# Splitting a projection on TensorE by channel blocks over the first states of a pair in a selective scan

**Profiler page.** One profiled execution on the slowest core, in us unless ns is written; L12 is line 12 of the kernel. 1 busy time (PEld: TensorE's weight loads), 2 busy tenths in 40 slices (PEclk: granted clock), 3 DMA queues, 4 the chain that ended last, 5 costly groups with the idle time before them and its releaser, 6 DMA issues. The chain is left out here.

```text
span 24171.0 us, 265157 instructions
## 1 busy us (share of the span) xinstructions
PE 18292.5 (76%) x76616; PEld 9520.5 (39%) x76616; DVE 20943.5 (87%) x23970; ACT 10983.1 (45%) x21369; POOL 12364.5 (51%) x8381
## 2 busy tenths in 40 slices
PE   4999999989777777767777776777767677777777
PEld 2666666655433333323333332333333233332345
DVE  6777777756899999989999998999999899999966
ACT  1333333321255555555555554555555455555533
POOL 1121211121066666666666666666666666666632
PEclk9999999999888887878888887878888788888889
DMA  4100101056622222234343433222222333434367
GB/s 108 29 25 25 29 25 29 23 170 179 161 63 69 61 71 69 63 69 81 72 82 72 84 72 82 75 84 76 83 87 73 80 74 78 79 74 83 72 180 209
DMA packets 1862621, 1945.97 MB, mean 81 GB/s; under 512 B 1378876, under 2 KB 1700478, under 8 KB 1811072
## 3 DMA queue, kind: packets, MB, share of 16 engines
q1 hardware_dynamic: 1836800, 1819.19, 31.4%
q0 software_dynamic: 24576, 113.27, 1.2%
HBM read 1412.67 MB, written 519.64 MB: 80 GB/s over the span
## 5 line engine op out<-in xcount | busy, mean ns | idle before, releaser
L1778 POOL TENSOR_TENSOR prod<-state,cb 128x1152 f32<-128x1152 f32 x3072 | 7768.1, 2529 | 5424.2 <-DVE state L1852 5294.1
L1584 PE MATMUL ybank<-prod,ident 128*128 128x384 f32 x18432 | 8674.7, 620 | 609.4 <-DVE yt L1863 599.8
L1852 DVE TENSOR_TENSOR_SCAN state<-decay,carry,drive_b 128x1154 f32<-128x1154 f32 x3072 | 8031.1, 2614 | 237.9 <-DVE drive_b L1836 202.6
L1584 PEld LDWEIGHTS ybank<-prod,ident 128*128 128x128 f32 x18432 | 4223.1, 240 | 3150.2 <-issue 1835.2
L1663 ACT ACTIVATE decay<-delta,a_neg 128x384 f32<-128x384 f32 x9216 | 4963.1, 602 | 23.2 <-POOL delta L1752 13.7
L1836 DVE TENSOR_TENSOR drive_b<-du,bbank 128x1155 f32<-128x1155 f32 x3072 | 4198.9, 1367 | 511.3 <-issue 112.0
L1575 PE MATMUL bbank<-bc,sel 96*128 96x384 bf16 x3072 | 1149.2, 374 | 3978.9 <-DVE drive_b L1836 3973.5
L1673 ACT ACTIVATE du<-carry 128x2 f32<-128x2 f32 x3072 | 632.9, 206 | 6995.7 <-DVE drive_b L1836 6995.7
L1575 PEld LDWEIGHTS bbank<-bc,sel 96*128 96x128 bf16 x3072 | 299.3, 97 | 6282.0 <-DVE drive_b L1836 5818.8
L343 POOL TENSOR_TENSOR a_centred<-a_xin,a_mean 96x3072 f32<-96x3072 f32 x48 | 322.8, 6724 | 3461.9 <-DMA a_xin<-x 3461.9
L1552 PE MATMUL pbank<-u,xpw 128*56 128x384 f32 x2304 | 1296.0, 708 | 128.1 <-DMA u<-xc 125.9
(11 more groups left out here) (160 smaller groups left out, 24855.2 us busy)
## 6 DMA issues: line engine op xcount, KB each, us to landing
cb<-c_rows SPq DMA_DIRECT2D x768, 768.0 KB, 7.7
u<-xc SPq DMA_DIRECT2D x96, 2304.0 KB, 19.1
ysum<-yt SPq DMA_DIRECT2D x96, 2304.0 KB, 10.8
yt<-ysum SPq DMA_DIRECT2D x72, 2304.0 KB, 21.4
c_rows<-xf SPq DMA_DIRECT2D x144, 480.0 KB, 12.9
s_xt<-x SPq DMA_DIRECT2D x12, 4608.0 KB, 29.3
a_xin<-x SPq DMA_DIRECT2D x48, 1152.0 KB, 7.2
x<-a_xin SPq DMA_DIRECT2D x48, 1152.0 KB, 5.6
```

What stands on the lines that cost most here:

```text
L1584: mm = pe.matmul(ybank[:, j, 0:LINE], ident[:, :], prod[n % 4][:, j, :], start=n == 0, stop=n == N - 1)
L1778: pool.tensor_tensor(prod[n % 4][:, :, :], state[n % 4][:, :, 0:LINE], cb[q % 2][:, n:n + 1, :].broadcast_to([128, NJ, LINE]), ALU.mult).t ...
L1852: sc = dve.tensor_tensor_scan(out=h, data0=a, data1=d, initial=carry[:, n, first:first + 1], op0=ALU.mult, op1=ALU.add)
```

**Old kernel.**

- time, median of 3 (lowest, highest): 24140.09 us (24138.06, 24178.97)
- profiled execution, its own time: 24172.66 us
- its span: 24171.0 us
- mean granted TensorE clock: 0.851 of full speed
- DVE (VectorE) busy: 20943.5 us, 87%
- PE (TensorE matmuls) busy: 18292.5 us, 76%
- POOL (GpSimd) busy: 12364.5 us, 51%
- ACT (ScalarE) busy: 10983.1 us, 45%

**Computes.**

```python
x2 = jnp.stack([x_hw, x_wh], axis=1)                   # by rows, by columns
xs = jnp.concatenate([x2, jnp.flip(x2, axis=-1)], axis=1)   # both ways: K = 4 directions
x_dbl = jnp.einsum('bkdl,kcd->bkcl', xs, x_proj_w)     # the projection of u
dts, Bsx, Csx = jnp.split(x_dbl, [R, R + N], axis=2)   # R = 12, N = 8 states
dts = jnp.einsum('bkrl,kdr->bkdl', dts, dt_projs_w)
A = -jnp.exp(A_logs)
delta = jax.nn.softplus(dts + dt_projs_b)
# for each position, channel d and state n:
h = jnp.exp(delta * A) * h + (delta * u) * B_n
y = sum over n of h_n * C_n                            # + D * u
```

**Patch.** x_proj makes one channel block's matmul for each call in place of three. The step calls it in states 0, 1 and 2, each time behind spread_b and ahead of add_up. The waits (for the tile u and for the bank) are at block 0, and the semaphore is raised by block 2. The matmuls, their operands and their order within the projection are the same.

```diff
-                def x_proj(it, q):
+                def x_proj(it, q, j):
 
                     s = at(it, q)
-                    if q % SUBS == 0:
+                    if j == 0 and q % SUBS == 0:
                         pe.wait_ge(u_in[q // SUBS % 2], tiles(it + 1))
-                    if later(s):
+                    if j == 0 and later(s):
                         pe.wait_ge(dt_taken, s * NJ)
-                    for j in range(NJ):
-                        mm = pe.matmul(pbank[0:XR, 0:LINE], xpw[:, k, j, :],
-                                       lines(u[q // SUBS % 2], j, col, first_line(q)),
-                                       start=j == 0, stop=j == NJ - 1)
-                    mm.then_inc(xp_done, 1)
+                    mm = pe.matmul(pbank[0:XR, 0:LINE], xpw[:, k, j, :],
+                                   lines(u[q // SUBS % 2], j, col, first_line(q)),
+                                   start=j == 0, stop=j == NJ - 1)
+                    if j == NJ - 1:
+                        mm.then_inc(xp_done, 1)
...
                             spread_b(it, q, n + 1)
                         elif one:
                             spread_b(*one, 0)
+                        if two and n < NJ:
+                            x_proj(*two, n)
                         if n >= 2:
                             add_up(it, q, n - 2)
                         elif before:
                             add_up(*before, n + N - 2)
-                        if two and n == 2:
-                            x_proj(*two)
                         if two and n >= 4 and n < 4 + NJ:
                             step_size(*two, n - 4)
```

More of the change, by code:

```diff
@@ L1586, in add_up @@
                     mm.then_inc(acc_done, 1)
-                x_proj(0, 0)
+                for j in range(NJ):
+                    x_proj(0, 0, j)
                 for j in range(NJ):
@@ L1591, in _ @@
                 spread_b(0, 0, 0)
-                x_proj(0, 1)
+                for j in range(NJ):
+                    x_proj(0, 1, j)
                 for j in range(NJ):
```

**Forecast.** The prediction took VectorE to bound the scan stage; a 61 us stall, with perhaps 20 us given back by earlier projection results, made 24140 + 40 = 24180 us, range 24090 to 24290.

**Effect.** Slower: a run takes 0.61% more time than it did.

The changed kernel took 24297.52 us (median; 24276.19 to 24315.69) against 24139.08 us before: ratio 1.0061, interval 1.0044 to 1.0079, so slower by 0.4 to 0.8%. The forecast was a loss of 40 us with 24290 us as the upper end; the loss was nearly four times that (158 us), and the median lies 7.5 us above the range. The forecast had given "slower by over 0.2%" a chance of 0.40 and "within 0.2%" 0.47, so the outcome was not the one it held likeliest.

A forecast was written before the change was run, and what follows sets the result against it.

The forecast's parts named there:

- VectorE bounds the stage, and moving the projection can gain next to nothing: Scan stage, some 16.5 ms: VectorE waits for almost nothing, so moving TensorE's projection removes next to nothing from the chain.
- 20 us to earlier results: Projection results that come earlier give back perhaps 20 us, since little waits for them.
- The deadline and its place: Sums of n = 7 queue behind block 1 on TensorE; VectorE takes their bank right after the drive of n = 2.
- The size of the stall: VectorE's wait for the sums of n = 7: a fifth of 384 pairs times 0.8 us, 61 us.
- strongest way beyond the sum: Case above the forecast: most slow pairs stall by a full microsecond, time 24290 us; no chance of its own.
- a projection of 4.32 us as a slow one: TensorE's projection: 4.32 us taken as slow, 1.4 us a block, hence an estimated 0.7 us for a fast block.
- the forecast's 0.5 to 1.2 us: Stall expected at the taking of the bank in each pair with slow sums: about 0.5 to 1.2 us.
- Fast pairs keep their slack: Pairs whose sums ran fast, ending 1.9 us before VectorE asked, would still have slack with block 1 ahead.
- The clock as a help: Added work in the first two states shortens TensorE's idle time, which should make slow sums of n = 7 rarer; no size.

**Why the time rose, and where the prediction was right and wrong.**

**The main cause.** The change puts one channel block of the projection into TensorE's queue between spread_b and the last sums of the previous pair (n = 7, made in state 1). VectorE takes the bank of these sums in the next state and has nothing else to do until it is full. With the block ahead, the sums come late in 169 of 384 pairs, by 0.94 us on average, where they came late in 15 before, by 0.25 us. With the waits at the four ends of a direction (19.4 us before, 20.7 us after), VectorE's idle time before it takes the bank rose from 23.2 to 179.2 us. The scan stage grew by 157.7 us, this wait by 156.0 us. With this one block put behind its sums and all the rest of the change kept, the wait was 19.4 us and the ratio to the kernel before 0.9992 (0.9983 to 1.0002).

**VectorE bounds the stage, and moving the projection can gain next to nothing: right.** (The forecast read gaps of 0.1 to 0.2 us ahead of the scans; 236.5 us over 3053 scans are 0.08 us on average, which changes nothing in the argument.) The projection's result did come much earlier. ScalarE's idle time until it could copy it out fell from 663.7 to 113.2 us in the scan stage:

```profile
L1623 ACT ACTIVATE bc<-pbank 32x384 bf16<-32x384 f32 x377 | 174.3, 462 | 113.2 <-PE pbank L1551 113.2
```

VectorE's idle time before it reads that copy stayed at 87 us (87.2 and 86.7). TensorE's idle time until the bank was taken fell from 599.8 to 237.2 us, and that bought nothing either. Nobody on the path was waiting for any of it. The forecast credited 20 us to earlier results; the scan stage grew by as much as the wait for the sums, so they are not there.

**The deadline and its place: right.** The forecast named the sums of n = 7 behind block 1 and the taking of the bank behind the drive of state 2. One block moved into state 0 alone left the time at a ratio of 0.9996 (0.9986 to 1.0006); moved into state 1 alone it made it 1.0181 (1.0164 to 1.0198); three blocks there gave 24995 us in one execution.

**The size of the stall: wrong, the step that failed.** The forecast took a fifth of 384 pairs (77) times 0.8 us, 61 us. Measured inside the directions were 169 pairs, 44%, times 0.94 us, 158.5 us. The mis-sized term is mainly the number of late pairs. The forecast had named this outcome as its strongest way beyond the sum, that most slow pairs stall by a full microsecond and the time comes to 24290 us, but did not take it as the likeliest.

- How often. The forecast took its fifth from a few pairs of a timeline, without a count, and from the argument that the added work keeps the clock up. The sums of n = 7 had in fact been slow (over 2.6 us) in 261 of 384 pairs before. They did become rarer, 157 after, but from many more than a few rows of a timeline showed. Lateness and slow sums go together: inside the directions 156 pairs had slow sums after, and 151 of them were late, against some 18 late pairs with fast sums.
- How much. The forecast read a projection of 4.32 us as a slow one, and halved its 1.4 us a block to 0.7 us for a fast one. That reading was wrong: over those 4.32 us the granted clock was 1.00, and they lie in a direction by columns. From the kernel before (the third value from the end is the clock):

```profile
14011.45:14015.77 4.32, 4.32 (x8) 0.84 (x8) 4.21 (x4) 1.73 (x4) 2.48 (x2) 1.00 0.96 218
```

By rows a block takes 0.85 us at the full clock and up to 1.53 us at half of it. By columns, where neighbouring positions lie eight numbers apart in u, its matmuls take 867 ns and more against 486 ns at best by rows, and the block 1.56 us at either clock. The median margin between the sums' end and VectorE's drive end was 1.97 us with fast sums and 0.4 us with slow sums before. After, it is 1.00 and -0.65 us by rows, and 0.29 and -0.95 us by columns. The median stall of a slow pair, 0.65 us by rows and 0.95 us by columns, thus lies in the forecast's 0.5 to 1.2 us, but partly by luck, as the price of a block behind it was misread. "Fast pairs keep their slack" held by rows, and only narrowly by columns, where nearly all the late pairs with fast sums lie.

The Trainium skill, in SBUF — State Buffer, section Door 1: The DMA port swizzle, describes SBUF in lines of 16 bytes, with a penalty for each access that crosses to a new one. The positions of a column lie 32 bytes apart in u, and the trace agrees in direction (867 against 486 ns); no run here changed the step alone.

**The clock as a help: right in direction.** The forecast expected that the added work makes slow sums rarer. The mean granted clock rose from 0.851 to 0.868 and the slow sums fell from 261 to 157. That work in state 0 does this, and not an earlier result, was shown by a matmul whose result is thrown away. With one block ahead of the sums of n = 7 and nothing in state 0 the kernel took 24615.21 us, with slow sums in 339 pairs and 440.5 us of waiting. With the wasted matmul added in state 0 it took 24329.77 us, with 164 and 187.6 us. TensorE went back and forth between its two levels of 1.2 and 2.4 GHz within a pair, and stood idle in between for 0.2 us to over 5 us at a time until the next drive was done. The Trainium skill, in TensorE: Matmul & The Clock Gate, section What's actually happening, states that "the default state is throttled, and activity releases the throttle." The run with the wasted matmul agrees with it. Read alone it could have promised a gain; here the higher clock only paid back part of a delay that the same change had made.

The place of a block counts for the clock too. The changed kernel with only block 1 put behind its sums had slow sums in 84 pairs, against 157 with it ahead; a block ahead of the sums of n = 7 and none in state 0 had 339, against 261 before. In both comparisons a block directly ahead of these sums went with more slow sums. The mean granted clock of the whole kernel does not show this: it was 0.854 with block 0 alone in state 0 and 96 slow sums, and 0.851 before with 261.

**What stays open.** Why one block in state 1 alone raised the slow sums from 261 to 339 pairs was not separated: the lost gap, the later state 2 or the waits of VectorE themselves may do it. That the step of eight numbers in u makes the projection by columns longer was not tested by itself either.

**What to carry to other kernels.**

On an engine that takes its work in the order of the program, as TensorE did these matmuls, and has time to spare, the question for moved work is not whether the engine has room, but what stands right behind it in the queue and when the bounding engine asks for that. Put such work behind the result with the nearest deadline, not ahead of it, and measure the margin over all iterations and both clock levels: here one pair in three had 1.97 us, and two in three had 0.4 us. A margin read from a few lines of a timeline gives the mechanism, but not its frequency. And before a duration is called slow or fast, read the granted clock over it.

**What the runs showed of the hardware that was not expected.**

- A wasted block in each pair, 752 more matmul records of this line in the trace, made a kernel 285 us faster (24615.21 to 24329.77 us), as the sums one state later ran more often at the fast clock (slow in 164 of 384 pairs instead of 339).
- The projection's matmuls by columns took 867 to 917 ns in the kernel before (median 868 ns at a granted clock of 1.0 and 916 ns at 0.5), those by rows 485 to 890 ns (486 and 889 ns). For the matmuls that read u by columns, the clock is hardly what limits.
- The place of one block decided how often the sums of n = 7 ran slow. With block 0 in state 0 and none in state 1 there were 96 slow sums of 384, with block 0 in state 1 and none in state 0 there were 339, against 261 with neither.
